# Eight products with the 0/1 matrix taken out ahead of the first projection

## The diff under test

The two calls `keep_clock(6, s_ps[0])` and `keep_clock(2, s_ps[0])` around the first transposes are dropped. The later `keep_clock(10, s_ps[1])` stays. The other lines of the diff only wrap the same sequence anew.

```diff
                 pe.wait_ge(sem["ident_loaded"], 16)
-                keep_clock(6, s_ps[0]), turn_rows("rows1", 0), keep_clock(2, s_ps[0]), whole_query(0), whole_query(1), query(2), query(3), query(4)
-                query(5), query(6), fold_delta(), query(7), gates_and_deltas(), key(0), gather(), key(1), value(0), spread_masks(0), scores(0)
...
+                turn_rows("rows1", 0), whole_query(0), whole_query(1), query(2), query(3), query(4), query(5), query(6), fold_delta(), query(7)
+                gates_and_deltas(), key(0), gather(), key(1), value(0), spread_masks(0), scores(0), value(1), scores(1), spread_masks(1), item(0)
...
```

More of the change, by code:

```diff
@@ L1176, in _ @@
                 pe.wait_ge(sem["ident_loaded"], 16)
-                keep_clock(6, s_ps[0]), turn_rows("rows1", 0), keep_clock(2, s_ps[0]), whole_query(0), whole_query(1), query(2), query(3), query(4)
-                query(5), query(6), fold_delta(), query(7), gates_and_deltas(), key(0), gather(), key(1), value(0), spread_masks(0), scores(0)
-                value(1), scores(1), spread_masks(1), item(0), fold(0), scores(2), item(1), turn(0), fold(1), scores(3), scores(4), fold(2), values(0)
-                turn(1), scores(5), fold(3), output(0), values(1), turn_item(0), turn(2), item(2), fold(4), output(1), turn(3), fold(5), values(2)
@@ L1181, in _ @@
[L1181 to L1188, removed]
@@ L1189, in _ @@
-                keep_clock(10, s_ps[1]), turn_rows("rows3", 1), logits(1), ups(0), gates(0), gates(1), turn_weights(1), ups(1), share(0), gates(2)
-                ups(2)
+                turn_rows("rows1", 0), whole_query(0), whole_query(1), query(2), query(3), query(4), query(5), query(6), fold_delta(), query(7)
+                gates_and_deltas(), key(0), gather(), key(1), value(0), spread_masks(0), scores(0), value(1), scores(1), spread_masks(1), item(0)
+                fold(0), scores(2), item(1), turn(0), fold(1), scores(3), scores(4), fold(2), values(0), turn(1), scores(5), fold(3), output(0)
@@ new lines, in _ @@
+                values(1), turn_item(0), turn(2), item(2), fold(4), output(1), turn(3), fold(5), values(2), scores(6), fold(6), output(2), values(3)
+                turn(4), scores(7), turn_item(1), output(3), item(3), turn_item(2), values(4), turn(5), fold(7), item(4), values(5), turn(6)
+                turn_rows("rows2", 0), output(4), turn_item(3), item(5), output(5), values(6), turn(7), item(6), turn_item(4), output(6), turn_item(5)
+                values(7), item(7), scores(8), output(7), turn_item(6), item(8), turn_item(7), scores(9), turn_rows("rows2", 1), item(9), scores(10)
@@ new lines, in _ @@
+                turn_item(8), item(10), turn(8), scores(11), item(11), turn_item(9), turn(9), values(8), item(12), turn_item(10), output(8), values(9)
+                turn_item(11), item(13), scores(12), turn(10), item(14), turn_item(12), output(9), item(15), turn(11), turn_item(13), values(10)
+                scores(13), turn_item(14), turn(12), values(11), scores(14), output(10), output(11), turn_item(15), turn(13), values(12), scores(15)
+                turn(14), residual(), values(13), output(12), turn_rows("rows3", 0), values(14), turn(15), turn(16), output(13), logits(0), values(15)
@@ L1192, in _ @@
+                values(16), output(14), output(15), output(16), turn_weights(0), keep_clock(10, s_ps[1]), turn_rows("rows3", 1), logits(1), ups(0)
+                gates(0), gates(1), turn_weights(1), ups(1), share(0), gates(2), ups(2)
                 for i in range(LAG, DUOS + 1):
```

## The program it belongs to

```python
x = x + attn(layernorm(x), Wq, Wk, Wv, Wg, Wd, Wo)              # 16 query heads, 4 key heads, causal, gated bias
x = x + xattn(layernorm(x), ctx, Wq, Wk, Wv, Wo, gq, gk)        # 16 heads, rmsnorm on q and k
x = x + ffn(layernorm(x), router, gate_up, down, shared...)     # 64 experts, top 8, and a shared expert

q_flat = hidden_states @ Wq                                     # the first projection
```

## Where the time went without the edit

| | |
|---|---|
| time, median of 3 | 229.37 us (229.27 to 230.39) |
| profiled execution, its own time | 228.88 us |
| its span on the slowest core (core 4) | 226.7 us |
| spans of cores 0 and 1, granted clock | 210.0 and 209.6 us, 1.000 |
| spans of cores 2 to 7, granted clock | 224.7 to 226.7 us, 0.862 to 0.867 |
| TensorE (PE) busy, core 4 | 218.6 us, 96% |
| share of PE in the chain that ended last | 94% |
| line 1174 (`keep_clock`) in that chain | 3% |
| the longest wait of PE | 4.2 us at the start, for the DMA of `s_ident` |

### Its profile

How to read it: one execution, slowest core, us unless ns; L and a number is a source line. 1 busy time by engine, 2 the same in 40 slices (tenths; PEclk the granted TensorE clock), 3 DMA queues, 4 the chain that set the end, 5 groups by cost and what they waited for, 6 DMA issues and landing times.

```text
span 226.7 us, 4135 instructions; the slowest of 8 cores (209.6 to 226.7 us)
## 1 busy us (share of the span) xinstructions
PE 218.6 (96%) x1485; PEld 205.3 (91%) x1485; DVE 147.8 (65%) x293; ACT 135.6 (60%) x312; POOL 108.7 (48%) x99
## 2 busy tenths in 40 slices
PE   2999999999999999999999999899999999999995
PEld 2899689898998889898899999799999999999993
DVE  2245489888898774887767666747556576645653
ACT  2387557787758846588878553366445555566320
POOL 1174031673185096364756540944553654766600
PEclk9988688888888888888888888888889999999999
DMA  6999965742300000610004079714655441000001
GB/s 103 273 344 309 273 213 143 255 139 71 103 39 0 3 0 0 229 65 0 3 3 139 0 258 262 257 64 139 181 202 168 146 142 48 0 3 0 4 0 46
DMA packets 7492, 26.20 MB, mean 116 GB/s; under 512 B 1072, under 2 KB 1968, under 8 KB 7472
## 3 DMA queue, kind: packets, MB, share of 16 engines
q1 hardware_dynamic: 7184, 25.83, 36.5%
q10 hardware_dynamic: 288, 0.11, 0.2%
HBM read 25.67 MB, written 0.26 MB: 114 GB/s over the span
## 4 chain that ended last, share of the span: by engine, by line
PE 94%; DVE 2%; DMA 1%; ACT 1%; issue 0%; ACTq 0%; DVEq 0%
PE bank L111 22%; PE bank L113 21%; PE bank L112 21%; PE bank L997 8%; PE bank L1081 4%; PE bank L1011 3%; PE bank L970 3%; PE bank L1174 3%; PE bank L916 2%; PE bank L1141 2%; PE bank L940 2%; DMA s_ident<-ident 1%; PE bank L978 1%; PE bank L885 1%; PE bank L960 1%; ACT s_probs L515 1%
## 5 line engine op out<-in xcount | busy, mean ns | idle before, releaser
L424 POOL TENSOR_TENSOR s_probs<-s_probs,s_rinv 128x512 f32<-128x512 f32 (+1 forms) x17 | 16.8, 992 | 28.6 <-DVE s_rinv L683 28.6
L765 DVE TENSOR_TENSOR s_act<-bank,s_silu 128x512 f32<-128x512 f32 x16 | 11.0, 690 | 18.5 <-PE bank L113 17.9
L430 POOL TENSOR_TENSOR s_item_rstd<-s_item_var,s_neghalf 128x4 f32<-128x4 f32 x16 | 16.2, 1010 | 14.3 <-DVE s_item_var L711 13.9
L111 PE MATMUL bank<-s_wdnH,s_innerL 128*128 128x256 f32 x64 | 18.4, 288 | 0.0
L112 PE MATMUL bank<-s_wdnL,s_innerH 128*128 128x256 f32 x64 | 18.4, 287 | 0.0
L113 PE MATMUL bank<-s_wdnH,s_innerH 128*128 128x256 f32 x64 | 18.4, 287 | 0.0
L578 ACT ACTIVATE s_silu<-bank 128x512 f32<-128x512 f32 x16 | 9.5, 596 | 14.6 <-PE bank L113 14.6
L585 ACT ACTIVATE s_innerH<-bank 128x512 fp32r<-128x512 f32 x16 | 9.5, 595 | 13.6 <-DVE bank L775 13.6
L440 POOL TENSOR_TENSOR s_wgu3L<-s_raw,s_wgu3H 128x512 fp32r<-128x512 f32 x8 | 11.2, 1421 | 9.9 <-ACT s_wgu3H L554 9.9
L758 DVE TENSOR_TENSOR s_wdnL<-s_raw,s_wdnH 128x512 fp32r<-128x512 f32 x16 | 13.9, 869 | 2.9 <-ACT s_wdnH L561 2.9
L440 POOL TENSOR_TENSOR s_wgu0L<-s_raw,s_wgu0H 128x512 fp32r<-128x512 f32 x8 | 11.1, 1413 | 8.0 <-ACT s_wgu0H L554 8.0
(11 more groups left out here) (239 smaller groups left out, 838.5 us busy)
## 6 DMA issues: line engine op xcount, KB each, us to landing
s_raw<-experts SPq DMA_DIRECT2D x16, 768.0 KB, 5.6
s_stage<-attn SPq DMA_DIRECT2D x17, 512.0 KB, 9.2
s_stage<-fold SPq DMA_DIRECT2D x8, 384.0 KB, 3.0
s_X<-x SPq DMA_DIRECT2D x1, 256.0 KB, 3.5
s_stage<-ctx SPq DMA_DIRECT2D x1, 256.0 KB, 5.5
s_raw<-shared SPq DMA_DIRECT2D x1, 256.0 KB, 2.7
out<-s_X SPq DMA_DIRECT2D x2, 128.0 KB, 1.8
s_router<-router SPq DMA_DIRECT2D x1, 66.0 KB, 3.4
```

Of the source, the lines that this page charges most:

```text
L111: nc.tensor.matmul(out, ll, rh, start=start, stop=False, skip_group_check=True)
L424: nc.gpsimd.tensor_tensor(probs, probs, unit_slot("rinv", u)[:, heads_of(i)].unsqueeze(2).to_broadcast(list(probs.shape)), ALU.mult).then_ ...
L430: nc.gpsimd.tensor_tensor(item_slot("item_rstd", r), item_slot("item_var", r), s["neghalf"][:], ALU.pow).then_inc(sem["item_rstd_ready"], 1)
L765: nc.vector.tensor_tensor(s["act"][:, d % ACT_RING, :], up_ps[d % 2][:], s["silu"][:, d % PAIRED, :], ALU.mult).then_inc(sem["act_ready"], 1)
```

## Forecast, written ahead of the run

TensorE, busy for 96% of the span, was taken to bound the kernel. The sum was 229.4 - 0.15 + 1.65 - 0.4 = 230.5 us, a little more if the gap keeps the clock down: 230.6 us, range 229.0 to 232.3 us.

## On the chip

The edit saved 6.4% of the run time.

The kernel takes 215.23 us (median; 214.44 to 230.16) against 229.37 us before: 0.936 of the time, 95% interval 0.934 to 0.938. The forecast was 230.6 us. The one timing of 230.16 us is an execution in which cores 4 and 5 ran at a mean granted clock of 0.864 and 0.869, as nearly all cores did before; the ratio is taken without it.

A forecast was written before the change was run, and what follows sets the result against it.

The forecast's parts named there:

- The products cost no time of their own.: Start of TensorE's work: nearly all the time of the eight unread products is a wait that stays without them.
- the 0.15 us counted for the last product: Ahead of the projection on core 4: the last product may hold it back by about 0.15 us, gained by removal.
- The clock will rise to 2.4 GHz later, and that costs 1.65 us, 1.5 us net.: TensorE's start: rise likeliest at 12.6 us instead of about 9.3 us; half of 3.3 us lost, less 0.15 us.
- The later start of work puts off the throttle by about 2 us, which gives back 0.4 us.: Core 4's clock fall to 0.81 near 13.8 us: if it follows the start of work, 0.19 x 2 = 0.4 us returns.
- The rival: Six throttled cores, having spent less work early, are granted more clock beyond the start: 228.0 us; faster by over 0.5%, chance 0.10.

## Looking back

### Why the prediction was wrong

Forecast were 230.6 us, a slowdown; measured were 215.23 us. The main cause: before, the granted clock of nearly every core pair fell to 0.81 of full speed at 13 to 14 us and stayed there until about 173 us; without the products it stays at 1.00 on all cores in four of five executions, and the slowest core's span goes from 226.7 to 213.1 us. Two neighbouring cores always fall together, so falls are counted below by pairs over all executions of a kernel: 100 of 108 pairs with the eight products, 1 of 20 without them.

- "The products cost no time of their own." Right, and the 0.15 us counted for the last product did not come back either. They filled waits for the normalised rows and for ScalarE's copy: without them the projection starts at 8.6 to 9.5 us over the eight cores, with them at 8.5 to 9.2 us, and on core 4 TensorE now waits 0.78 us for that copy.
- "The clock will rise to 2.4 GHz later, and that costs 1.65 us, 1.5 us net." The mechanism was right; the size was short in the profiled execution. The rise moved from 8.1-10.0 us to 12.1-15.0 us (forecast: 11 to 14.6, likeliest 12.6). The two cores that had not fallen price it alone: 210.0 to 212.0 us and 209.6 to 212.5 us, so 2.0 and 2.9 us. Over all executions the cores that kept their clock averaged 210.8 us with the eight products (16 cores) and 212.2 us without them (38 cores), 1.4 us apart, close to the forecast.
- "The later start of work puts off the throttle by about 2 us, which gives back 0.4 us." This is the step that failed. The fall was taken as something that any start of work brings and that only moves. It is an event that can stay away altogether, worth 14 us. The rival, that the throttled cores would be granted more clock for longer, had the right sign, but at 228.0 us and with a chance of 0.10 it was priced as a small shift too.
- The profile before had the price in it: on one chip, in one execution and with one program, cores 0 and 1 had clock 1.000 and 210 us, the others 0.86 and 225 to 227 us. A gap of 15 to 17 us between cores of equal work asked for a term of its own, whatever its cause.

What made the eight products bring the fall, as far as the runs show it:

- It is not an early rise of the clock alone, nor the step from 0/1 products to real ones alone: with sixteen more of the same products ahead of the projection the rise was as early (6.7 to 9.3 us), the projection followed them wholly at the upper level, the time was 215.69 us and no pair of 16 fell.
- It is not the moment in the launch: with the eight products kept and the whole sequence put off by about 3.5 us, the projection started as late (11.6 to 13.3 us) as with sixteen more products (11.3 to 12.7 us), and 16 of 16 pairs fell (233.65 us).
- It is not the products in high and low parts that follow the projection's f32 part: with these held back to 14.3-15.0 us the fall came at 13.1 to 13.8 us, while TensorE stood idle (232.47 us, 16 of 16 pairs).
- It hangs on the operands: with random operands in place of the 0/1 matrix, all else in place but for a wait for the tokens, 2 of 20 pairs fell where 100 of 108 had (214.99 us).
- It hangs on the number too: with only the first six of the products 15 of 44 pairs fell (228.09 us), with only the last two 5 of 16 (230.02 us).

Together, as the reading that fits these runs best: the fall comes where two rises of load lie close to each other, the step from 1.2 to 2.4 GHz and the step from products of a 0/1 matrix to products of real numbers. The traces, one of each kernel, can be sorted by how far the clock's first rise lay from the projection's first product. In the kernels with 0/1 products or none, 16 of the 17 pairs fell in which both cores rose within 3.1 us of it, and none of the 15 in which one of the two rose 3.2 us or more away from it; the one exception is cores 0 and 1 of the kernel with the eight products, at 1.2 and 0.4 us. The change parts the two steps, since the projection then begins at 1.2 GHz and the clock rises 3.3 to 6.0 us into it. Sixteen further products part them by bringing the rise 3.3 us and more ahead of the real numbers. Random operands part them in another way: the rise still lay within 1.5 us of the projection, and no pair of the trace fell, but the real numbers then began 3.3 to 6.0 us ahead of the rise.

What stays open: the boundary near 3 us was read from the traces afterwards and no run varied the distance by itself, keeping the products. That the fall answers a step in current is a guess, as no trace here shows a current. Chance is left as well: a pair of one and the same kernel fell in one execution and not in another, and with random operands 2 of 20 pairs fell all the same.

The Trainium skill, TensorE: Matmul & The Clock Gate, section "Seeing it yourself", tells of a peak-current limiter at 13/16 of the clock that takes a whole die once three of its cores run dense matmuls, depends on the operands, and holds while the load lasts. The trace agrees on the level (0.81) and the runs on the operands. They differ on the rest, and the measurement decides: pairs of cores fell and not dies, eight cores ran dense work at 1.00 for about 198 us after the change, and the fall ended near 173 us under full load.

### What to carry to other kernels

When cores with equal work differ in granted clock, price that difference first; here it was 12 to 15 us beside 2 to 3 us for everything else that the change touched. Warm-up products that start the clock early can cost more than they give if they multiply a 0/1 matrix and the real work begins as the clock rises. Two ways round it were measured. Operands like those of the real work gave the shortest time of all, 212.68 us, but two of five executions still had a fallen pair (227.55 and 229.49 us). Sixteen more products, which end well behind the rise, gave 215.56 to 215.94 us in all four. Dropping the products gave 214.44 to 215.29 us in four of five. Such a change is judged on many executions and all cores, since a single fallen pair sets the time of the chip.

### What the runs showed of the hardware

- The granted clock fell to 0.81 by pairs of neighbouring cores (0-1, 2-3, 4-5, 6-7), both or neither in each execution; in one execution cores 4 and 5 had 0.864 while 6 and 7 had 0.998.
- In every profiled execution a fall lasted 159 to 163 us, on both cores of a pair equally long to 0.01 us and begun 0.2 us apart: from 13.7 to 173.0 us on core 4 before, from 18.0 to 180.8 us on core 2 with the start put off. Then the clock went back to 1.00 with TensorE busy throughout. Other executions differ: in one of the kernel before, cores 0 to 3 had a mean clock of 0.82 over spans of 230.5 to 232.3 us, so there the fall took nearly the whole run.
- It came 3.7 to 7.7 us behind the start of the projection, in one kernel at a moment when TensorE was idle: what stands just ahead of a fall in the trace need not be what brought it.
- At 0.81 the stream of 256-column products took only 12% longer (on core 4, 100 instructions against 112 in 13 us), not the 23% of 1/0.81.
- With the eight products kept and TensorE idle for 2.0 to 5.1 us ahead of the projection, four cores that had risen went back to 0.5 from about 12 to 15.5 us, and the time was 218.66 us: waiting cost more than eighteen products whose result nobody reads (215.69 us).
